# Copying maxima and logits ahead of the slot-5 exponential on ScalarE

## The diff under test

In slot 5 ScalarE takes the copy of the maxima and that of the logits before the exponential of the slot; before, they stood behind it. `minus_max` is parted in two, so that the transfer of the maxima is issued behind the exponential. For the other half, in slot 0, the order stays as it was.

```diff
                 a.activation(m_neg[half][it % 2][:, :], bk[0:H // 2, 0:S], ACT.Copy, scale=-1.0).then_inc(act_m, 1)
+
+            def place_maxima(it, half):
+
                 eng.wait_ge(act_m, 2 * it + half + 1)
 
                 a.dma_start(q_stack[it % NSTK][ROWS:P:TILE, 4 * half:4 * half + 4, :].bitcast(F32),
...
                 for p in range(SLOTS):
+                    if p == 5:
+
+                        if there(smax):
+                            minus_max(smax, 0)
+                        if there(norm - 1) and is_cross(norm - 1):
+                            it = norm - 1 - B
+                            eng.wait_ge(pe_lg, it + 1)
+                            a.activation(tables.lg[:, it * ST:(it + 1) * ST, :].rearrange("p t e -> p (t e)"),
+                                         misc[2][:, S:S + ST * E], ACT.Copy).then_inc(act_lg, 1)
                     if there(now):
                         exponentials(now, p)
+                    if p == 5 and there(smax):
+                        place_maxima(smax, 0)
                     if p == 0:
...
                         if there(now):
                             minus_max(now, 1)
+                            place_maxima(now, 1)
...
-                    if p == 5:
-                        if there(smax):
-                            minus_max(smax, 0)
-                        if there(norm - 1) and is_cross(norm - 1):
-                            it = norm - 1 - B
-                            eng.wait_ge(pe_lg, it + 1)
-                            a.activation(tables.lg[:, it * ST:(it + 1) * ST, :].rearrange("p t e -> p (t e)"),
-                                         misc[2][:, S:S + ST * E], ACT.Copy).then_inc(act_lg, 1)
```

## What the kernel has to compute

```python
def _attn(q_in, k_in, v_in, wq, bq, wk, bk, wv, bv, wo, bo, causal):
    Q = (q_in @ wq + bq).reshape(Bq, Sq, H, HD)
    Kp = (k_in @ wk + bk).reshape(Bq, Sk, H, HD)
    V = (v_in @ wv + bv).reshape(Bq, Sk, H, HD)
    scores = jnp.einsum('bqhd,bkhd->bhqk', Q, Kp) / jnp.sqrt(jnp.float32(HD))
    if causal:
        scores = jnp.where(mask, scores, -jnp.inf)
    a = jax.nn.softmax(scores, axis=-1)
    return jnp.einsum('bhqk,bkhd->bqhd', a, V).reshape(Bq, Sq, Dm) @ wo + bo
x = _layernorm(x + _attn(x, x, x, *sa, True), ln1_g, ln1_b)
x = _layernorm(x + _attn(x, encoder_output, encoder_output, *ca, False), ln2_g, ln2_b)
x = _layernorm(x + _moe(x, router_w, router_b, e_w1, e_b1, e_w2, e_b2), ln3_g, ln3_b)
```

## Where the time went without the edit

| | |
|---|---|
| median of 3 | 1343.05 us (1339.75 to 1343.84) |
| profiled execution: time, span | 1336.82 us, 1334.9 us |
| TensorE busy | 1158.7 us (87%) |
| VectorE busy | 984.1 us (74%) |
| ScalarE busy | 845.7 us (63%) |
| GpSimd busy | 620.2 us (46%) |
| attention part | about the first 700 us |

### Profiler output for the unedited kernel

How to read it: one execution, slowest core, us unless ns; L and a number is a source line. 1 busy time by engine, 2 the same in 40 slices (tenths; PEclk the granted TensorE clock), 3 DMA queues, 4 the chain that set the end, 5 groups by cost and what they waited for, 6 DMA issues and landing times. The chain is left out here.

```text
span 1334.9 us, 32402 instructions
## 1 busy us (share of the span) xinstructions
PE 1158.7 (87%) x11271; PEld 988.3 (74%) x11271; DVE 984.1 (74%) x1749; ACT 845.7 (63%) x1676; POOL 620.2 (46%) x865
## 2 busy tenths in 40 slices
PE   4499999999999999999876139999999999999955
PEld 3377777777766676776544129999999999999833
DVE  2358787888888887878552768888888888888636
ACT  2145555545566565656442129999999999999744
POOL 3004554455545535353326253445555455544348
PEclk9689999999999999989676559999999999999979
DMA  5887888778877887867400337767777677778265
GB/s 123 157 163 167 176 174 172 162 183 186 161 184 182 171 175 171 158 153 135 96 10 16 124 118 260 230 220 233 244 240 227 226 224 236 243 225 228 77 211 182
DMA packets 169988, 234.50 MB, mean 176 GB/s; under 512 B 20256, under 2 KB 130336, under 8 KB 169888
## 3 DMA queue, kind: packets, MB, share of 16 engines
q1 hardware_dynamic: 158112, 203.77, 60.7%
q0 software_dynamic: 10048, 28.85, 6.6%
q10 hardware_dynamic: 1728, 0.53, 0.2%
HBM read 175.98 MB, written 56.39 MB: 174 GB/s over the span
## 5 line engine op out<-in xcount | busy, mean ns | idle before, releaser
L429 ACT ACTIVATE probs<-t_bank 128x768 f32<-128x768 f32 (+1 forms) x256 | 234.9, 918 | 277.2 <-PE t_bank L701 140.1
L1400 DVE TENSOR_TENSOR wl<-w_raw,wh 128x512 fp32r<-128x512 f32 x312 | 215.1, 691 | 24.1 <-ACT wh L1366 2.7
L534 DVE TENSOR_REDUCE maxima<-s_bank 128x4 f32<-128x1024 f32 x128 | 156.1, 1220 | 68.9 <-PE s_bank L674 68.1
L1366 ACT ACTIVATE wh<-w_raw 128x512 fp32r<-128x512 f32 x312 | 198.9, 639 | 6.6 <-PEq L960 6.6
L374 POOL TENSOR_TENSOR ot_lo<-ot,ot_hi 128x256 fp32r<-128x256 f32 x64 | 45.5, 732 | 320.1 <-ACT ot_hi L484 320.1
L1442 PE MATMUL h_bank<-xh,wh 128*128 128x256 f32 x624 | 180.5, 289 | 1.5 <-DVE xl L1404 1.5
L1442 PE MATMUL h_bank<-xl,wh 128*128 128x256 f32 x624 | 177.3, 284 | 0.0
L1442 PE MATMUL h_bank<-xh,wl 128*128 128x256 f32 x624 | 176.8, 283 | 0.0
L1394 DVE TENSOR_TENSOR hl<-h,hh 128x256 fp32r<-128x256 f32 x312 | 132.6, 425 | 60.0 <-ACT h L1356 54.8
L1424 PE MATMUL y_bank<-wh,hl 128*128 128x256 f32 x624 | 176.0, 282 | 0.0
L1424 PE MATMUL y_bank<-wh,hh 128*128 128x256 f32 x624 | 175.6, 281 | 0.2 <-DVE hl L1394 0.2
(11 more groups left out here) (270 smaller groups left out, 2892.3 us busy)
## 6 DMA issues: line engine op xcount, KB each, us to landing
w_raw<-in_L_xattn_e_w_dram SPq DMA_DIRECT2D x78, 1024.0 KB, 5.4
q_stack<-qk_bounce SPq DMA_DIRECT2D x64, 256.0 KB, 4.5
k_stack<-qk_bounce SPq DMA_DIRECT2D x64, 256.0 KB, 6.9
qk_bounce<-q_hi SPq DMA_DIRECT2D x32, 256.0 KB
qk_bounce<-q_lo SPq DMA_DIRECT2D x32, 256.0 KB
qk_bounce<-k_hi SPq DMA_DIRECT2D x32, 256.0 KB
qk_bounce<-k_lo SPq DMA_DIRECT2D x32, 256.0 KB
q_stack<-qk_bounce SPq DMA_DIRECT2D x64, 128.0 KB, 5.0
```

What stands on the lines that cost most here:

```text
L429: a.activation(probs[g % 2][:, 2 * (p % 2):2 * (p % 2) + 2].rearrange("p h a s -> p h (a s)")[:, :, 0:cols], t_bank[:, :].rearrange("p (h ...
L534: v.tensor_reduce(maxima[s][:, :, half, :, i].rearrange("p q c -> p c q"), s_bank[:, :].rearrange("p (c q k) -> p c q k", c=2, q=ST), axis ...
L1366: a.activation(piece(wh[near.parity], j), piece(w_raw[near.parity], j), ACT.Copy).then_inc(act_w, 1)
L1400: v.tensor_tensor(piece(wl[near.parity], j), piece(w_raw[near.parity], j), piece(wh[near.parity], j).bitcast(F32), ALU.subtract).then_inc( ...
```

## On the chip

New time over old: 0.9747, so faster.

| | before | after |
|---|---|---|
| median | 1342.53 us (1339.75 to 1343.84) | 1308.95 us (1305.27 to 1309.76) |
| ratio | | 0.9747, 95% interval 0.9722 to 0.9772 |
| profiled execution: time, span | 1336.82 us, 1334.9 us | 1309.76 us, 1307.9 us |
| TensorE busy | 1158.7 us | 1142.9 us (87%) |

The kernel became 33.6 us faster; 1322 us were predicted. Both programs have the same number of instructions, so all of it is waiting and clock: TensorE's busy time fell by 15.8 us with the same 11,271 matmuls, and its idle time by 11.2 us.

The account below looks back on a forecast made before the run. TensorE was taken to set the pace, with one gap per cycle in slot 5. Removing 28 us, plus 3, less a third given back, gave about 21 us: 1343 - 21 = 1322 us, range 1311 to 1339.

Parts of the forecast that it names:

- the mechanism in the cross stage: Cross stage, slot 5: output product starts about 1.3 us earlier per cycle, exponential 0.1 to 0.2 us later; 16.8 us over 11 cycles.
- the term for the idle time: Both stages, TensorE's waits: 28 us removed, plus 3, less a third given back, about 21 us saved.
- all cycles around the measured ones: Cycles around the measured self and cross ones: they raise the removed waits from about 24 to about 28 us.
- 6.9 us of waits for the copy: Self stage, slot 5: output product's waits for ScalarE's copy of the maxima, 6.9 us over 16 cycles, counted as removed.
- 3 us more: Self stage: maxima's transfer issued about 1 us earlier, cutting TensorE's 8.1 us of waits for both halves' transfers; counted as 3 us.
- a third given back: Whole sum: a third of the gain lost to VectorE's reductions, the transfers and the slightly later exponential.
- the very wait in which it would come back: Self stage: TensorE's wait for the maxima's transfers, 8.1 us before; a shorter slot 5 would otherwise lengthen it.

## Review

### Why the prediction was right on the side and wrong on the size

**The main cause.** In the cycles that copy the router's logits, the output product waited for its bank until ScalarE had run the exponential, copied the maxima, issued the transfer (0.5 us during which it starts nothing) and copied the logits. With both copies ahead of the exponential and the issue behind, a cycle fell from 20.8 us, or 22.0 us with a stretch at the lower clock, to 19.5 us. With the exponential left in front and only the issue moved behind both copies the kernel took 1325.6 us, against 1342.9 us for the kernel before in that session. With the new order in these cycles alone the kernel took 1310.5 us; with the new order in all others alone it took 1339.7 us, against 1341.8 us for the kernel before in the same session and 1309.0 us for the whole change.

**Right: the mechanism in the cross stage.** The prediction read off one slot 5 that the product would start about 1.3 us earlier and that the exponential would hardly move. The exponential started 0.85 us behind the turned maxima, as before (0.86), and full-clock cycles got 1.25 us shorter. Nine of them are 11 us.

**The step that failed: TensorE's clock, which the sum put at nothing.** The sum counted idle time alone, 21 us of it. In the profiled executions the idle time fell by 11.2 us only; TensorE's busy time, for the same matmuls, fell by 15.8 us, nearly all of it in the two stretches in which the granted clock rose (6.9 us in the ten cycles with logits, 8.1 us in the last three). So the term for the idle time was too large, and the clock, which had no term, more than made up for it. Five of the nine steady cycles with logits had a mean granted clock of 0.92 and took 1.2 us more for the same 202 matmuls; within such a slot matmuls of 256 columns followed each other in 0.21 us, and in 0.12 us in the changed kernel. These are its two levels, 1.2 and 2.4 GHz. The profile of before had it: 0.96 over the cycles with logits, 0.99 over those before. That idle time brings it down was shown by filling it: with the transposes of slot 5 done three times instead of once in the old kernel, eight of the nine cycles took 20.8 us and all of them kept the full clock, and the kernel got 0.6% faster (0.34% to 0.86%) while doing more work. The Trainium skill, "TensorE: Matmul & The Clock Gate", section "Part 1: The HAM clock gate", says that a monitor sets the engine's clock between two levels by how busy it has lately been; the runs agree, 20.8 us with the gap filled against 22.0 us without.

**Missed: the last three cycles.** They fell from 71.2 to 59.0 us, and the prediction, which allowed 4 us for all cycles around the measured ones, gave them hardly anything. There is less work for TensorE in them (502 matmuls, where three steady cycles have 606), so each wait weighs more, and the mean clock rose from 0.74 to 0.88. About 4 us of the 12.2 are idle time and 8 busy time. The clock's part is not there in each execution: of four traces with the new order in these cycles three show 58.9 to 59.5 us at a clock of 0.88 or 0.89, and one 66.7 us at 0.74; four with the exponential still in front show 68.7 to 71.7 us at 0.73 to 0.76. What made the one differ is open.

**Wrong: the self stage.** The step was that 6.9 us of waits for the copy would go there, and that 3 us more would come from an earlier issue of the transfer. The 6.9 us went, and came back as 7.8 us of waiting for that transfer three slots later (8.1 to 15.9 us, all of it for the half issued in slot 5; the prediction had put it to both halves); the first 18 cycles took 343.2 us before and 345.6 us after. The waits were also fewer and longer, and right behind two of them, of 2.0 and 1.8 us, the clock fell; these cycles took 21 us instead of about 19. The transfer was issued earlier but did not land earlier. Counted from the transpose that turns the maxima (medians of 16 transfers), it was issued after 1.9 us and landed after 6.8 us in the kernel before, 0.8 and 7.0 us in the changed one, and 1.7 and 6.7 us when the issue was held until the exponential had ended, with a time of 1311.3 us. What sets the landing is open. The transfer engines were busy for 82% of these cycles; where little else ran, in the last cycles, the same transfer landed 1.65 us behind its issue. Holding back 512 KB of writes that are issued behind the transfer did not help (6.6 us from issue to landing instead of 6.1, and the kernel took 1334.3 us). The Trainium skill, "DMA: Bandwidth & Descriptors", section "Queues, rings and completion order", says that the write that counts up a transfer's semaphore lands only after every earlier write of the same transfer engine, whatever its queue. The traces can't settle whether this holds the transfer of 8 KB, since a semaphore's events do not tell the transfer engine: in the changed kernel it landed behind the last event of the first query write, issued 2.2 us ahead of it, in 11 of 16 cases, and behind that of the second, issued 1.5 us ahead of it, in none. No run took the earlier transfers away.

**Wrong: "a third given back" taken from the whole.** One flat discount stood for both stages. The nine steady cycles with logits gave nothing back, and the self stage all. The prediction named the very wait in which it would come back, but then counted a gain for it.

**The sum as it came out**, from the profiled spans: self stage and first cross cycles +2.5 us, the ten cycles with logits -16.8 us (about 11 waits, 6 clock), the last three -12.2 us (about 4 waits, 8 clock), ahead of and behind these -0.5 us: 27.0 us. The medians say 33.6 us, since the profiled execution of before was a quick one.

### What to carry to other kernels

Where one engine has to copy two things out of a bank that another engine waits for, let nothing stand between the copies, least of all the issue of a transfer: that swap alone gave 1.15%. Read the granted clock cycle by cycle where a cycle repeats with two lengths: an idle gap of the engine that sets the pace can cost as much again in clock as it does in waiting. An earlier issue of a transfer is not an earlier landing: here it landed 6.7 to 7.0 us behind the turned maxima, whether it was issued 0.8 or 1.9 us behind them. Before counting a gain, compare how long the same transfer took in stages of different load.

### What the runs showed of the hardware

- With a gap of TensorE of 1.37 us once per cycle of 21 us, beside shorter ones, its clock came down in five of nine cycles; with 0.66 us left of the gap it fell in two of nine, and with none in none.
- In the self stage of the changed kernel the clock fell twice, at 199.6 and 353.2 us, each time right behind a wait of 1.8 to 2.0 us; other waits as long passed without it.
- The same transfer of 8 KB, issued about 0.9 us later in the cycle, took 1.0 us less from issue to landing (5.1 us instead of 6.1, medians of 16), and 1.65 us where little else ran.
- Adding eight useless transposes to each cycle with logits left those at full clock as long (20.8 us), and none ran partly at the lower clock, which took 22.0 us.
